# A convolution stage: VectorE's partial sums in PSUM, two taps moved to TensorE

**Profile.** One profiled execution on the slowest core, in us unless ns is written; L12 is line 12 of the kernel. 1 busy time (PEld: TensorE's weight loads), 2 busy tenths in 40 slices (PEclk: granted clock), 3 DMA queues, 4 the chain that ended last, 5 costly groups with the idle time before them and its releaser, 6 DMA issues.

```text
span 134.9 us, 2558 instructions; the slowest of 8 cores (130.1 to 134.9 us)
## 1 busy us (share of the span) xinstructions
PE 124.5 (92%) x876; PEld 114.6 (85%) x876; DVE 97.2 (72%) x316; ACT 75.6 (56%) x189; POOL 44.4 (33%) x67
## 2 busy tenths in 40 slices
PE   7997999999689999999996999999999997999980
PEld 7995899899589999998895797878889895999970
DVE  0195387457866999874898978989898986898023
ACT  4535862835432749657783476968574761675230
POOL 5233749812932520003851523333231124000011
PEclk9999998888868999888899689999999999999997
DMA  4899998171999980000000000000000000000001
GB/s 100 224 298 299 322 329 260 80 233 25 315 270 299 334 314 12 0 0 0 2 0 2 5 0 0 2 0 0 7 0 0 0 5 0 0 0 5 0 0 39
DMA packets 2463, 12.75 MB, mean 95 GB/s; under 512 B 273, under 2 KB 529, under 8 KB 2194
## 3 DMA queue, kind: packets, MB, share of 16 engines
q1 hardware_dynamic: 2450, 12.59, 30.5%
HBM read 12.46 MB, written 0.13 MB: 93 GB/s over the span
## 4 chain that ended last, share of the span: by engine, by line
PE 67%; DVE 19%; issue 5%; POOL 4%; ACT 2%; POOLq 0%; DVEq 0%
PE bank L382 10%; PE bank L483 10%; PE bank L387 9%; PE bank L383 9%; PE bank L635 4%; POOL rs L370 3%; PE bank L392 3%; PE bank L376 3%; DVE st L339 2%; PE bank L660 2%; DVE c1F L1145 2%; DVE xhat L354 2%; DVE hg L1019 2%; PE bank L688 1%; PE bank L694 1%
## 5 line engine op out<-in xcount | busy, mean ns | idle before, releaser
L370 POOL TENSOR_TENSOR rs<-ve,minus_half 128x1 f32<-128x1 f32 x20 | 11.6, 584 | 56.6 <-DVE ve L347 56.4
L1115 DVE SCALAR_TENSOR_TENSOR p<-bank,router,g 128x256 f32<-128x256 f32 x32 | 15.2, 481 | 12.9 <-ACT g L815 10.8
L815 ACT ACTIVATE g<-bank,router 128x256 f32<-128x256 f32 x32 | 14.9, 473 | 16.4 <-PE bank L387 16.3
L382 PE MATMUL bank<-x1hi,w1hi 128*128 128x256 f32 x64 | 22.4, 350 | 0.4 <-ACT x1hi L769 0.4
L483 PE MATMUL bank<-expert,p 128*128 128x128 f32 x128 | 21.1, 295 | 0.0
L1333 POOL TENSOR_TENSOR w1lo<-expert,w1hi 128x512 fp32r<-128x512 f32 x14 | 17.6, 1278 | 9.4 <-ACT w1hi L763 9.4
L383 PE MATMUL bank<-x1hi,w1lo 128*128 128x256 f32 x64 | 19.1, 299 | 0.0
L387 PE MATMUL bank<-x1lo,w1hi 128*128 128x256 f32 x64 | 19.1, 298 | 0.0
L483 PEld LDWEIGHTS bank<-expert,p 128*128 128x128 f32 x128 | 18.7, 210 | 0.0
L392 PE MATMUL bank<-mean_of 128*128 128x128 f32 x98 | 15.3, 301 | 1.0 <-POOL euler L1316 1.0
L392 PEld LDWEIGHTS bank<-mean_of 128*128 128x128 f32 x98 | 14.3, 219 | 1.0 <-POOL euler L1316 1.0
(11 more groups left out here) (212 smaller groups left out, 294.2 us busy)
## 6 DMA issues: line engine op xcount, KB each, us to landing
expert<-in_expert SPq DMA_DIRECT2D x7, 768.0 KB, 9.1
tern<-in_tern SPq DMA_DIRECT2D x1, 2816.0 KB, 18.6
att_w<-in_att_w SPq DMA_DIRECT2D x1, 1536.0 KB, 10.8
late<-in_late SPq DMA_DIRECT2D x1, 887.5 KB, 16.3
expert<-in_expert SPq DMA_DIRECT2D x1, 512.0 KB, 6.6
router<-in_router SPq DMA_DIRECT2D x1, 264.0 KB, 6.8
first<-in_first SPq DMA_DIRECT2D x1, 256.0 KB, 2.9
second<-in_second SPq DMA_DIRECT2D x1, 256.0 KB, 3.5
```

The source lines that it names most:

```text
L370: nc.gpsimd.tensor_tensor(rs[:, t:t + 1], ve[:, t:t + 1], minus_half[:, 0:1], ALU.pow).then_inc(steps.sem, 1)
L382: nc.tensor.matmul(dst, whi, xhi, start=start, stop=False)
L815: nc.scalar.activation(g[:, s % 2, :], gate_bank[s % 2][:, 0:N], ACT.Gelu_apprx_tanh, bias=router[:, at:at + 1]).then_inc(moe_gelu, 1)
L1115: nc.vector.scalar_tensor_tensor(out=p[:, e % 2, j, :], in0=up_bank[s % 2][:, 0:N], scalar=router[:, at:at + 1], in1=g[:, s % 2, :], op0=A ...
```

**Timings so far.**

| | us |
|---|---|
| time, median of 3 runs | 135.74 (135.04 to 136.27) |
| profiled execution, its own time | 136.69 |
| its span on the slowest core (core 2) | 134.9 |
| spans of the eight cores | 130.1 (core 5) to 134.9 (core 2) |
| mean granted TensorE clock, core 2 and core 5 | 0.927 and 0.991 |
| busy on core 2: PE, DVE, ACT, POOL | 124.5, 97.2, 75.6, 44.4 |

**Reference program.**

```python
def conv1d_grouped(x, w, b, groups):
    y = jax.lax.conv_general_dilated(x, w, window_strides=(1,), padding=[(2, 2)],
                                     dimension_numbers=('NCH', 'OIH', 'NCH'), feature_group_count=groups)
    return y + b[None, :, None]

h = x.transpose(0, 2, 1)
h = conv1d_grouped(h, conv1_w, conv1_b, c)   # 128 channels -> 512: four outputs j for each channel, five taps k
h = gelu(h)
h = conv1d_grouped(h, conv2_w, conv2_b, c)   # 512 -> 128: the four j of a channel and their five taps summed
h = h.transpose(0, 2, 1)
h = layernorm(h + x, ln0_g, ln0_b)
```

**Patch.** VectorE's running sums leave SBUF for bank 1 of PSUM, which is free at that time: the first-stage sum of j = 1, from which the GELU then reads, and both second-stage sums, of which the last step of one goes to SBUF so that the closing addition has one operand in each memory. The second-stage taps (0, 3) and (0, 4) go from VectorE to TensorE, which so gets eight diagonals and VectorE eight products. The addition of expert 6 takes place at step 30 of the experts' loop where it was at step 31.

```diff
@@ -40,8 +40,8 @@
 
 C1_PE, C1_VEC, C1_POOL = (0, 3), 1, 2
 GELU_ORDER = (1, 0, 2, 3)
-PE2 = [(0, 0), (0, 1), (0, 2), (3, 0), (3, 1), (3, 2)]
-VEC2 = [(1, 2), (1, 3), (1, 4), (0, 3), (0, 4), (2, 2), (2, 3), (2, 4), (3, 3), (3, 4)]
+PE2 = [(0, 0), (0, 1), (0, 2), (0, 3), (0, 4), (3, 0), (3, 1), (3, 2)]
+VEC2 = [(1, 2), (1, 3), (1, 4), (2, 2), (2, 3), (2, 4), (3, 3), (3, 4)]
 POOL2 = {0: [(1, 0), (1, 1)], 3: [(2, 0), (2, 1)]}
 TERN_CUT = 1024
 LAST_K = 2
@@ -402,7 +402,7 @@
         turn_bank = [bank[4], bank[3]]
         sum_turned = [bank[4][:, 0:P], bank[3][:, N:N + P]]
         kv_w_bank, q_bias_bank = [bank[5]] + [bank[6]] * (L - 1), bank[2]
-        conv_bank, c2_bank = [bank[5], bank[0]], bank[6:8]
+        conv_bank, c2_bank, vec_bank = [bank[5], bank[0]], bank[6:8], bank[1]
         kv_bank, q_bank, small_bank, kvm_bank = bank[0:2], [bank[2], bank[7]], bank[5], bank[6]
         o_bank, h_bank = q_bank, turn_bank
         kmean, den = small_bank[:, 0:1], small_bank[:, 32:32 + T * HEADS]
@@ -618,7 +618,7 @@
                 nc.tensor.matmul(c2_bank[t][:, 0:D], c2P[:, tile(t)], ident, start=False, stop=False)
             pe.wait_ge(conv_vec.sem, conv_vec.after("both"))
             for t in range(T):
-                nc.tensor.matmul(c2_bank[t][:, 0:D], c2F[:, 0, tile(t)], ident, start=False, stop=True).then_inc(conv_pe.sem, 1)
+                nc.tensor.matmul(c2_bank[t][:, 0:D], c2F[:, 1, tile(t)], ident, start=False, stop=True).then_inc(conv_pe.sem, 1)
             pe.wait_ge(conv_act.sem, conv_act.after(f"gelu{GELU_ORDER[-1]}"))
             early_kv(0, conv_pe, conv_act, conv_vec)
             turn(pe, conv_pe, xhat, turn_bank, conv_vec, warm=conv_bank[0])
@@ -869,7 +869,7 @@
                     act.wait_ge(conv_pool.sem, conv_pool.after("tap1", TAPS - 2))
                 else:
                     act.wait_ge(conv_vec.sem, conv_vec.after("tap1", TAPS - 1))
-                src = conv_bank[C1_PE.index(j)][:, 0:N] if j in C1_PE else c1F[:, j, inner]
+                src = c1F[:, j, inner] if j == C1_POOL else (conv_bank[C1_PE.index(j)] if j in C1_PE else vec_bank)[:, 0:N]
                 nc.scalar.activation(c1F[:, j, inner], src, ACT.Gelu, bias=col("c1_b", j)).then_inc(conv_act.sem, 1)
                 for at in POOL2.get(j, ()):
                     act.wait_ge(conv_act.sem, conv_act.after(f"gelu{at[0]}"))
@@ -1103,7 +1103,7 @@
             aside = {3: [route_hidden], 6: [route_norm], 11: [route_compare], 12: [route_rank], 13: [route_second], 15: [route_weights],
                      18: [lambda: add(0)], 19: [lambda: add(3)], 20: [lambda: add(2)], 22: [lambda: add(1)], 23: [add_bias],
                      24: [lambda: add(4)], 26: [lambda: kv_bias(0)], 27: [lambda: add(5), lambda: kv_bias(1)], 28: [lambda: kv_bias(2)],
-                     29: [lambda: kv_bias(3)], 31: [lambda: add(6)]}
+                     29: [lambda: kv_bias(3)], 30: [lambda: add(6)]}
             MAKE_FROM = 15
             for s in range(STEPS):
                 e, j = divmod(s, FC)
@@ -1135,9 +1135,8 @@
             for t in range(T):
                 dve.wait_ge(conv_act.sem, conv_act.after("x2F", t))
             dve.wait_ge(set_pool.sem, set_pool.after("x2pad"))
-            inner = slice(PAD, PAD + N)
             for k in range(TAPS):
-                c1, w = c1F[:, C1_VEC, inner], col("c1_w", C1_VEC * TAPS + k)
+                c1, w = vec_bank[:, 0:N], col("c1_w", C1_VEC * TAPS + k)
                 if k == 0:
                     nc.vector.tensor_scalar(c1, x2F[:, 0:N], w, None, ALU.mult).then_inc(m.sem, 1)
                 else:
@@ -1150,7 +1149,8 @@
             nc.vector.tensor_tensor(q_bias[:, 0:L], q_bias_bank[:, 0:L], late[:, at:at + L], ALU.add).then_inc(m.sem, 1)
             for n, (j, k) in enumerate(VEC2):
 
-                c2, w = c2F[:, n % 2, :], col("c2_w", j * TAPS + k)
+                so_far, w = vec_bank[:, (n % 2) * N:(n % 2 + 1) * N], col("c2_w", j * TAPS + k)
+                c2 = c2F[:, 0, :] if n == len(VEC2) - 2 else so_far
                 dve.wait_ge(conv_act.sem, conv_act.after(f"gelu{j}"))
                 if n == 0:
                     nc.vector.tensor_scalar(c2, c1F[:, j, k:k + N], w, col("c2_b"), ALU.mult, ALU.add).then_inc(m.sem, 1)
@@ -1158,11 +1158,11 @@
                     nc.vector.tensor_scalar(c2, c1F[:, j, k:k + N], w, None, ALU.mult).then_inc(m.sem, 1)
                 else:
                     dve.wait_ge(m.sem, m.after("tap2", n - 2))
-                    nc.vector.scalar_tensor_tensor(out=c2, in0=c1F[:, j, k:k + N], scalar=w, in1=c2,
+                    nc.vector.scalar_tensor_tensor(out=c2, in0=c1F[:, j, k:k + N], scalar=w, in1=so_far,
                                                    op0=ALU.mult, op1=ALU.add).then_inc(m.sem, 1)
 
             dve.wait_ge(m.sem, m.after("tap2", len(VEC2) - 1))
-            nc.vector.tensor_tensor(c2F[:, 0, :], c2F[:, 0, :], c2F[:, 1, :], ALU.add).then_inc(m.sem, 1)
+            nc.vector.tensor_tensor(c2F[:, 1, :], vec_bank[:, N:2 * N], c2F[:, 0, :], ALU.add).then_inc(m.sem, 1)
 
             dve.wait_ge(q_biased, L + 1)
             nc.vector.tensor_copy(q_bias[:, L:2 * L], q_bias_bank[:, L:2 * L]).then_inc(m.sem, 1)
```

**Forecast.** VectorE's chain bounds the convolution now, TensorE after the change. Between a gain of nothing (core 2) and 0.85 us (core 5) it took 0.5 us off: 135.2 us, within 134.1 and 136.2.

**After the run.** The edit saved 3.0% of the run time.

The changed kernel takes 131.91 us (median of 4 runs, 130.92 to 134.84) against 135.81 us (135.04 to 136.27) before, and 0.9695 of the time before, with a 95% interval of 0.9618 to 0.9772. The forecast was 135.2 us.

What follows compares the result with a forecast made beforehand.

Steps and rivals of the forecast that it cites:

- What bounds the stage: End of the convolution: VectorE's sum sets the end; on core 2 TensorE idles 0.82 us before the last product.
- VectorE's gain: VectorE's convolution chain: two of ten second-stage products dropped, the rest 0.48 us instead of 0.58; done over 2 us earlier.
- TensorE then sets the end: Convolution's second stage: TensorE's products grow from 24 to 32 records, 2.84 to 3.79 us, plus 0.7 us of small products.
- On core 2 gain nothing: Convolution on core 2, the slowest: the last product would start near 73.0 us, as now.
- the halfway value of 0.5 us: Whole kernel: 0.5 us off, taken between no gain on core 2 and 0.85 us on core 5.
- Everything behind it shifts with it.: Behind the convolution: the stage is passed once, so all later work moves by the stage's gain.
- The strongest way to the other side: TensorE gets a lower clock behind the stage, or its second-stage products run slow: 136.7 us; slower by over 1%: 0.10.
- the taps for a help: Convolution's second stage: VectorE drops two of its ten products, part of its being done over 2 us earlier.
- The forecast of no effect for expert 6: Experts' loop: the added expert sum lands in idle time of VectorE and moves nothing.

Runs made afterwards that it cites:

- second and third trace: The kernel before, with no edit, traced in two more executions: 136.84 us (second) and 137.85 us (third).

**Why the prediction was wrong.**

The gain has two causes. The path through the convolution is 1.1 us shorter (9.74 to 8.63 us at full clock, from the first product of its first stage to the last product of its second), because VectorE, with its partial sums in PSUM, no longer makes TensorE wait. And with TensorE's pause of 1.2 us the fall of its clock behind the pause is gone, which had struck 19 of the 32 cores traced with the pause, none of the 48 traced with the pause gone or filled, and cost a core 0.4 to 3.3 us. A typical core gained 1.4 us (130.3 to 128.9), and the slowest of eight, which is the time, 3.9 us (135.81 to 131.91). How much of the 2.5 us between these two is the clock behind the pause stays open, as said at the end of this section.

- **What bounds the stage.** The forecast was that VectorE's chain set the end, with TensorE waiting 0.82 to 1.22 us for it. That was right.
- **VectorE's gain.** It was put at 0.48 us for each product with a sum in PSUM, against 0.58 us, and over 2 us in all. Measured: 476 to 490 ns each (547 the first of the second stage), and the sum is complete 7.1 us behind the start of the first-stage products instead of 9.7. Right, but the mean of 0.58 us hid the reason: between SBUF tiles most running sums took 471 to 487 ns, no more than in PSUM, and six of the fifteen products, each in part beside an addition of GpSimd, took 745 to 946 ns. With the sums in SBUF the first second-stage product took 0.85 us and GpSimd's first addition 1.00 us; with the sums in PSUM they took 0.55 and 0.73 us. The Trainium skill, "SBUF — State Buffer", section "SBUF: two separate sides", has VectorE and GpSimd share a pair of ports, held for a whole instruction, which VectorE needs when it reads two tensors from SBUF or runs in a two-port mode. By that rule a sum in PSUM frees both engines, and the trace agrees.
- **TensorE then sets the end.** Right: its second-stage products were put at 3.79 us and took 3.73, the small products behind them at 0.7 us and took 0.5, and for a core at full clock a gain of 0.85 us was worked out, 1.1 us measured.
- **"On core 2 gain nothing", and the halfway value of 0.5 us.** This step missed. It took the first-stage products of that one execution, 5.45 us at a granted clock of 0.81 on cores 0 to 3, for the usual state of the slowest core. In both later traces of the unchanged kernel they took 4.56 us on all sixteen cores, so every core there had the 1.1 us to gain. The slowest core is another one each time, and what makes it the slowest lies outside the stage.
- **"Everything behind it shifts with it."** This is the step that cost most. It doesn't shift, it runs faster: behind the pause 19 of 32 traced cores went on at 1.2 GHz. The row of the clock on the page of before had a 6 in the 23rd slice, just behind the convolution, and on three of the four cores 4 to 7 the mean clock was 0.979 to 0.981. The forecast used neither. The Trainium skill, "TensorE: Matmul & The Clock Gate", section "Part 1: The HAM clock gate", says that the slow clock is the default and activity releases it. By that rule a pause ahead of the attention layers is paid for twice, and the runs agree. With five idle products put into the pause, the stage as long as ever, no core of two traces had a low clock behind the convolution, and cores with a mean clock under 0.99 went from 108 of 144 to 9 of 80. With the pause put back into the changed kernel they went from 1 of 40 to 37 of 80, and the time from 131.9 to 134.96 us, for only 1.24 us more of stage; the cores of that trace show 1.4 us of this without a low clock and 2.0 to 2.1 with one behind the pause, and the rest was lost elsewhere.
- **The strongest way to the other side** had the clock fall because the pause goes. It has the sign wrong: the pause was what made it fall.
- **The parts.** The sums in PSUM alone took 131.3 us, the taps alone 132.5, both 131.9. The forecast took the taps for a help. By themselves they are one, since they too fill the pause (the stage goes from 9.74 to 8.94 us, and no traced core has a low clock behind it). Together with the sums they cost 0.9 us of it (7.75 against 8.64), as VectorE is ready in time with all ten products and TensorE is the bound. The forecast of no effect for expert 6 was right: moved alone 135.8 against 136.0 us, put back 132.0 against 131.9.

What stays open is the split of the 2.5 us that the slowest core gained beyond the typical one. Cores in the unchanged kernel also lose 3.5 to 6 us among the experts, in a stretch of half clock behind a shortage of work, and in its second and third trace the slowest core of eight was such a one (135.0 and 136.0 us), ahead of the one with the longest stretch behind the convolution (132.3 and 135.0); with expert 6 moved alone it was one of the latter kind (132.0). The changed kernel has that as well (core 6 of its trace, 133.1 us), and so has the filled one, whose median of 134.5 us is only 0.8 us under the unchanged kernel because one core stood at 132.7 to 133.5 us in five of its ten executions. The changed kernel, with expert 6 in either place, had a core with a mean clock under 0.99 in only 2 of 12 executions. Whether the change makes the experts' stretch rarer or this was chance is not shown; as far as it is rarer, that is a third part of the 3.9 us which the clock behind the pause did not give. The best executions allow an estimate of the rest: 133.28 us unchanged and 132.33 with the pause filled, so the clock behind the pause gives about 1.0 us where no core met the experts' stretch, and the changed kernel's 130.92 gives 1.4 us more for the path.

**What to carry to other kernels.**

A wait of TensorE is worth more than its length, if the clock falls behind it: look at the granted clock of every core for some 10 us behind a pause before pricing its removal, and try a few unread products in it as a cheap test. On eight cores, price a change on the slowest core of several executions, since one profile's slowest core may be slow for a reason of its own. When two changes relieve the same wait, time each alone: the second may only load the engine that has become the bound.

**What the runs showed of the hardware.**

- TensorE fell to 1.2 GHz without ever being idle for long. It had a pause of 0.45 us and then one of 1.22 us, and was busy for 0.78 of 2 us in the stretch around the last of them. With both pauses the clock fell on 19 of 32 traced cores, with one of 1.09 us alone on 2 of 8, and with the one of 0.45 us alone on none of 16.
- The same instructions at the same times met it on some cores and not on others, and the stretch at 1.2 GHz lasted about 3, 7 or 10 us, although TensorE was busy for 4.00 of 4 us in it. At half clock the attention layers leave fewer gaps, and that was not enough to bring the clock back at once.
- In the first trace of the kernel before, cores 0 to 3 had a granted clock of 0.81 from about 22 to 37 us and 52 to 67 us (0.81 in both stretches on core 2), and cores 4 to 7 for the first 4 to 5 us of it, which is neither of the two levels; none of the ten other traces showed it. "TensorE: Matmul & The Clock Gate" of the Trainium skill, section "Seeing it yourself", tells of a limit on the current that takes a whole die to 13/16 once a third core of it computes densely, and holds it there while the load lasts. By that rule it would be 0.8125 in every trace. The size agrees with the row; the same load without it in ten traces, and its end after 15 us in this one, do not.
- VectorE's first tap, which reads one SBUF operand and no running sum, took 0.49 us with its result in PSUM and 0.35 us in SBUF. That loss is small beside the up to 0.47 us that a running sum in SBUF lost beside GpSimd's additions.
